# Wide attention: weights normalised on GpSimd ahead of their transposes, which follow the scores by three steps

### What does this kernel compute?

```
q = (xn @ Wq).reshape(b, n, H, DH).transpose(0, 2, 1, 3) * scale
k, v = (kv[..., :DH], kv[..., DH:])                 # one k and v for all heads
k = jnp.concatenate([nk, k], axis=1)                # the null key comes first
v = jnp.concatenate([nv, v], axis=1)
sim = jnp.einsum('bhid,bjd->bhij', q, k)
sim = sim + bias                                    # null column, then attn_bias
sim = jnp.where(causal_mask, neg, sim)
sim = jnp.where(mask_p[:, None, None, :], sim, neg)
attn = jax.nn.softmax(sim, axis=-1)
out = jnp.einsum('bhij,bjd->bhid', attn, v)
out = out.transpose(0, 2, 1, 3).reshape(b, n, INNER) @ Wo
```

### What was edited?

The sums are inverted after each step and not after each unit. GpSimd multiplies the weights of a step (both heads, and the null column where there is one) by the inverse in place. TensorE turns a step's weights once they have been normalised, three steps behind the scores where it was two. The spread inverse, its transposes (line 742), its copy (line 801) and the multiplication of the outputs are gone; the outputs are copied out of PSUM. The share of the null key is copied and not multiplied.

```diff
--- before.py
+++ after.py
@@ -553,6 +553,7 @@
 
 TILES = (3, 0, 2, 1)
 BIG = 3.0e38
+LAG = 3
 
 
 class TurnTable:
@@ -563,12 +564,10 @@
         self.place, self.engine, self.count, self.freed = {}, {}, {}, []
         self.done = [{"dve": 0, "act": 0}]
         for i in range(steps + TPB):
-            if 2 <= i < steps + 2:
-                s, qt = (i - 2) // TPB, TILES[(i - 2) % TPB]
+            if LAG <= i < steps + LAG:
+                s, qt = (i - LAG) // TPB, TILES[(i - LAG) % TPB]
                 for heads in head_groups(qt):
                     self.add((s, qt, heads[0]), "act" if (qt, heads[0]) in ((3, 1), (0, 0)) else "dve")
-            if i % TPB == 3 and i >= TPB + 3:
-                self.add((i // TPB - 1, "inverse"), "act")
 
     def add(self, block, engine):
         now = dict(self.done[-1])
@@ -608,14 +607,12 @@
         nmax = st.sb("nmax", [P, 2, TPB, 2])
         rsum = st.sb("rsum", [P, 2, TPB, 2])
         rinv = st.sb("rinv", [P, 2, TPB, 2])
-        spread = st.sb("spread", [P, 2, TPB, P])
-        inverse = st.sb("inverse", [P, 2, N])
         psS = st.ps("psS", [P, 4, N])
         psT = st.ps("psT", [P, 3, N])
         psO = st.ps("psO", [P, N])
-        s_out, negated, nulls_in, probs, t_out, t_dve, t_act, inv, spread_in, pv_out, o_in, bias_ready = (
+        s_out, negated, nulls_in, probs, t_out, t_dve, t_act, inv, normed, pv_out, o_in, bias_ready = (
             st.sem(x) for x in ("s_out", "negated", "nulls_in", "probs", "t_out", "t_dve", "t_act", "inv",
-                                "spread_in", "pv_out", "o_in", "bias_ready"))
+                                "normed", "pv_out", "o_in", "bias_ready"))
         weighed = st.sem("weighed")
         bias_in = [st.sem(f"bias_in{n}") for n in range(4)]
         t_in = {"dve": t_dve, "act": t_act}
@@ -670,17 +667,19 @@
                 pool.tensor_copy(S[:, s % 2, :, :, 0], nnull[:, b * TPB:(b + 1) * TPB, 2 * pair:2 * pair + 2])\
                     .then_inc(nulls_in, 1)
 
+            def normalise(i):
+                s, qt = step(i)
+                n = (qt + 1) * P
+                pool.wait_ge(inv, i + 1)
+                x = S[:, s % 2, qt, :, 1 - null:1 + n]
+                pool.tensor_tensor(x, x, rinv[:, s % 2, qt, :].unsqueeze(2).to_broadcast([P, 2, n + null]), ALU.mult)\
+                    .then_inc(normed, 1)
+
             def null_weight(s):
                 pair, b = unit(s)
-                pool.tensor_tensor(pnull[:, b * TPB:(b + 1) * TPB, 2 * pair:2 * pair + 2], S[:, s % 2, :, :, 0],
-                                   rinv[:, s % 2, :, :], ALU.mult).then_inc(weighed, 1)
-
-            def spread_inverse(s):
-                pool.wait_ge(inv, s + 1)
-                if s >= 2:
-                    pool.wait_ge(t_out, turns.place[s - 2, "inverse"] + 1)
-                r = rinv[:, s % 2, :, :].unsqueeze(2).unsqueeze(4).to_broadcast([P, TPB, per // 2, 2, span])
-                pool.tensor_copy(spread[:, s % 2, :, :].rearrange("p t (r h d) -> p t r h d", h=2, d=span), r)                    .then_inc(spread_in, 1)
+                pool.wait_ge(normed, TPB * (s + 1))
+                pool.tensor_copy(pnull[:, b * TPB:(b + 1) * TPB, 2 * pair:2 * pair + 2], S[:, s % 2, :, :, 0])\
+                    .then_inc(weighed, 1)
 
             if side is not None:
                 causal(0)
@@ -689,7 +688,8 @@
                 null_column(0)
                 null_column(1)
             for s in range(UNITS):
-                spread_inverse(s)
+                for i in range(TPB * s, TPB * (s + 1)):
+                    normalise(i)
                 if null:
                     null_weight(s)
                     if s + 2 < UNITS:
@@ -725,7 +725,7 @@
 
             def turn(i):
                 s, qt = step(i)
-                pe.wait_ge(probs, 2 * i + 2)
+                pe.wait_ge(normed, i + 1)
                 for heads in head_groups(qt):
                     k, col = bank((s, qt, heads[0])), 0
                     for h in heads:
@@ -734,13 +734,6 @@
                                                 C.ident[:, :])
                             col += P
                     last.then_inc(t_out, 1)
-
-            def turn_inverse(s):
-                pe.wait_ge(spread_in, s + 1)
-                k = bank((s, "inverse"))
-                for qt in range(TPB):
-                    last = pe.transpose(psT[:, k, qt * P:(qt + 1) * P], spread[:, s % 2, qt, :], C.ident[:, :])
-                last.then_inc(t_out, 1)
 
             def values(s, blocks):
                 pair, b = unit(s)
@@ -762,10 +755,9 @@
             for i in range(STEPS + 2 * TPB):
                 if i < STEPS:
                     scores(i)
-                if 2 <= i < STEPS + 2:
-                    turn(i - 2)
+                if LAG <= i < STEPS + LAG:
+                    turn(i - LAG)
                 if i % TPB == 3 and TPB < i < STEPS + TPB:
-                    turn_inverse(i // TPB - 1)
                     values(i // TPB - 1, (0,))
                 if i % TPB == 1 and i > 2 * TPB:
                     values(i // TPB - 2, (1, 2, 3))
@@ -794,23 +786,14 @@
                                        psT[:, k, 0:m * (qt + 1) * P].rearrange("p (h k q) -> p h k q", h=m, q=P),
                                        ACT.Copy).then_inc(t_act, 1)
 
-            def copy_inverse(s):
-                act.wait_ge(t_out, turns.place[s, "inverse"] + 1)
-                if s >= 2:
-                    act.wait_ge(o_in, s - 1)
-                act.activation(inverse[:, s % 2, :], psT[:, turns.place[s, "inverse"] % 3, :], ACT.Copy)\
-                    .then_inc(t_act, 1)
-
             load_table(act, st, ACT.Exp, C.ident[:, 0:1])
             for i in range(STEPS + TPB):
                 if i < STEPS:
                     exps(i, 0)
-                if 2 <= i < STEPS + 2:
-                    copy_turned(i - 2)
+                if LAG <= i < STEPS + LAG:
+                    copy_turned(i - LAG)
                 if i < STEPS:
                     exps(i, 1)
-                if i % TPB == 3 and i >= TPB + 3:
-                    copy_inverse(i // TPB - 1)
 
         @block.vector
         def _(dve):
@@ -840,17 +823,16 @@
                                         psT[:, k, 0:m * (qt + 1) * P].rearrange("p (h k q) -> p h k q", h=m, q=P))\
                             .then_inc(t_dve, 1)
 
-            def invert(s):
-                dve.wait_ge(probs, 2 * TPB * (s + 1))
-                dve.reciprocal(rinv[:, s % 2, :, :], rsum[:, s % 2, :, :]).then_inc(inv, 1)
+            def invert(i):
+                s, qt = step(i)
+                dve.wait_ge(probs, 2 * i + 2)
+                dve.reciprocal(rinv[:, s % 2, qt, :], rsum[:, s % 2, qt, :]).then_inc(inv, 1)
 
             def outputs(s):
                 pair, b = unit(s)
                 dve.wait_ge(pv_out, s + 1)
-                dve.wait_ge(t_act, turns.count[s, "inverse"])
                 r = slice(rows(pair, 0).start, rows(pair, 1).stop)
-                dve.tensor_tensor(qT[r, group(pair), b * N:(b + 1) * N], psO[r, :], inverse[r, s % 2, :], ALU.mult)\
-                    .then_inc(o_in, 1)
+                dve.tensor_copy(qT[r, group(pair), b * N:(b + 1) * N], psO[r, :]).then_inc(o_in, 1)
 
             if loads is not None:
                 loads.wait(dve)
@@ -858,10 +840,10 @@
                 if i < STEPS:
                     negate(i, 0)
                     negate(i, 1)
-                if 2 <= i < STEPS + 2:
-                    copy_turned(i - 2)
-                if i % TPB == 1 and TPB < i < STEPS + TPB:
-                    invert(i // TPB - 1)
+                if LAG <= i < STEPS + LAG:
+                    copy_turned(i - LAG)
+                if 1 <= i < STEPS + 1:
+                    invert(i - 1)
                 if i % TPB == 2 and i > 2 * TPB:
                     outputs(i // TPB - 2)
```

### Where does the old version spend its time?

How to read it: one execution, slowest core, us unless ns; L and a number is a source line. 1 busy time by engine, 2 the same in 40 slices (tenths; PEclk the granted TensorE clock), 3 DMA queues, 4 the chain that set the end, 5 groups by cost and what they waited for, 6 DMA issues and landing times. The chain is left out here.

```text
span 2355.1 us, 34787 instructions
## 1 busy us (share of the span) xinstructions
PE 1994.6 (85%) x11332; PEld 1091.7 (46%) x11332; DVE 1272.3 (54%) x3459; ACT 984.7 (42%) x2474; POOL 312.0 (13%) x484
## 2 busy tenths in 40 slices
PE   3799889969999766998588879978878786999698
PEld 2455545545563333555345534435445353555343
DVE  4677547636755463774656444354434435776243
ACT  1466246616633312663124423334434343565133
POOL 0010010001103200110020020024224130000000
PEclk8899979989999987999798889989999998899799
DMA  1620020012300002220000012100000006000121
GB/s 46 183 63 2 5 73 1 1 61 66 97 6 1 21 3 65 68 68 7 23 19 2 4 54 72 36 7 11 6 15 1 16 10 155 27 1 1 38 69 48
DMA packets 86000, 85.30 MB, mean 36 GB/s; under 512 B 23542, under 2 KB 62875, under 8 KB 85851
## 3 DMA queue, kind: packets, MB, share of 16 engines
q1 hardware_dynamic: 85850, 83.45, 12.4%
HBM read 82.71 MB, written 16.42 MB: 42 GB/s over the span
## 5 line engine op out<-in xcount | busy, mean ns | idle before, releaser
L117 ACT ACT_TABLE_LOAD x40 | 51.3, 1283 | 239.9 <-PEq L90 239.8
L781 ACT ACTIVATE l1b_at_S<-l1b_at_S,l1b_at_nmax 128x513 f32<-128x513 f32 (+3 forms) x128 | 71.1, 556 | 59.2 <-DVE l1b_at_nmax L825 46.7
L781 ACT ACTIVATE l0b_at_S<-l0b_at_S,l0b_at_nmax 128x513 f32<-128x513 f32 (+3 forms) x128 | 71.1, 556 | 57.2 <-DVE l0b_at_nmax L825 45.8
L825 DVE CUSTOM_DVE_ANT_0 l1b_at_S<-l1b_at_psS,l1b_at_bias,l1b_nnull 128x512 f32<-128x512 f32 (+3 forms) x128 | 65.1, 546 | 47.2 <-PE l1b_at_psS L715 37.9
L781 ACT ACTIVATE l3b_at_S<-l3b_at_S,l3b_at_nmax 128x513 f32<-128x513 f32 (+3 forms) x128 | 71.1, 557 | 45.7 <-DVE l3b_at_nmax L825 45.5
L781 ACT ACTIVATE l0c_at_S<-l0c_at_S,l0c_at_nmax 128x513 f32<-128x513 f32 (+3 forms) x128 | 71.1, 556 | 45.7 <-DVE l0c_at_nmax L825 45.6
L825 DVE CUSTOM_DVE_ANT_0 l0b_at_S<-l0b_at_psS,l0b_at_bias,l0b_nnull 128x512 f32<-128x512 f32 (+3 forms) x128 | 65.1, 546 | 45.8 <-PE l0b_at_psS L715 37.1
L781 ACT ACTIVATE l0a_at_S<-l0a_at_S,l0a_at_nmax 128x512 f32<-128x512 f32 (+3 forms) x128 | 71.0, 555 | 44.0 <-DVE l0a_at_nmax L825 44.0
L2217 DVE TENSOR_TENSOR l3f_x_hid<-l3f_x_a,l3f_x_cb 128x512 f32<-128x512 f32 x64 | 44.3, 693 | 78.2 <-ACT l3f_x_a L2198 77.1
L2217 DVE TENSOR_TENSOR l2f_x_hid<-l2f_x_a,l2f_x_cb 128x512 f32<-128x512 f32 x64 | 44.3, 693 | 77.9 <-ACT l2f_x_a L2198 76.6
L825 DVE CUSTOM_DVE_ANT_0 l0c_at_S<-l0c_at_psS,l0c_T,l0c_nnull 128x512 f32<-128x512 f32 (+3 forms) x128 | 65.0, 547 | 36.7 <-PE l0c_at_psS L715 36.7
(11 more groups left out here) (1129 smaller groups left out, 4853.9 us busy)
## 6 DMA issues: line engine op xcount, KB each, us to landing
bias_copies_l0c<-bias_table_l0c SPq DMA_DIRECT2D x1, 5112.0 KB, 25.5
bias_copies_l0a<-bias_table_l0a SPq DMA_DIRECT2D x1, 5112.0 KB, 26.6
bias_copies_l3b<-bias_table_l3b SPq DMA_DIRECT2D x1, 5112.0 KB, 26.5
l0c_T<-bias_copies_l0c SPq DMA_DIRECT2D x4, 1024.0 KB, 8.9
l0a_T<-bias_copies_l0a SPq DMA_DIRECT2D x4, 1024.0 KB, 8.6
l0b_at_bias<-in_fside_16xSxS SPq DMA_DIRECT2D x16, 256.0 KB, 3.6
l1b_at_bias<-in_fside_16xSxS SPq DMA_DIRECT2D x16, 256.0 KB, 3.7
l2f_x_w<-in_L_ffn_W SPq DMA_DIRECT2D x16, 256.0 KB, 3.0
```

What stands on the lines that cost most here:

```text
L117: act.activation(st.sb(f"table_{func.name}{n}", [P, 1])[:, :], x, func, scale=0.0)
L781: act.activation(x, x, ACT.Exp, bias=nmax[:, s % 2, qt, h:h + 1], scale=-1.0, accum_out=rsum[:, s % 2, qt, h:h + 1]).then_inc(probs, 1)
L825: dve.tensor_tensor_reduce(out=S[:, s % 2, qt, h, 1:1 + n], in0=psS[:, i % 2 * 2 + h, 0:n], in1=add, scale=-1.0, scalar=nnull[:, b * TPB + ...
```

### What were the times without the change?

| what | us |
|---|---|
| median of 3 runs | 2352.22 (2344.74 to 2359.57) |
| the profiled execution's own time | 2357.28 |
| its span | 2355.1 |
| PE, DVE, ACT, POOL busy | 1994.6, 1272.3, 984.7, 312.0 |
| line 825, DVE, l1b, all four widths | 65.1 in 128 instructions, mean 546 ns |
| line 781, ACT, l1b, all four widths | 71.1 in 128 instructions, mean 556 ns |

### Faster or slower?

Run time went up by 1.7%.

The changed kernel takes 2393.91 us (median of 5 runs, 2391.14 to 2404.19) where the kernel before took 2355.09 us beside it (5 runs, 2344.74 to 2359.57). The ratio is 1.0172, with a 95% interval of 1.0152 to 1.0193: slower by 1.7%, about 39 us. The profiled execution of the changed kernel is the longest of its five, 2404.19 us; what it shows of single stretches is read with that in mind.

A forecast was written before the change was run, and what follows sets the result against it. The prediction took a 9.1 us loop through TensorE, VectorE and GpSimd to bound each unit, so the saving goes uncollected; with 11 to 28 us for masks and about 1 us filling per pipeline it put about +20 us: 2370 us, range 2315 to 2400.

The forecast's parts named there:

- The sum: Whole kernel: the gains and costs of all stages together come to about +20 us.
- TensorE's list is full: Wide attentions: a unit takes 9.10 us of back-to-back TensorE work; removing the turned inverse saves 0.62 us, at most 50 us.
- the gain is not collected: l0c, l0a and l3b: the pipeline becomes bound by a loop at its old length, change 0 to +8 us together.
- a loop through GpSimd's product of the 384 keys: Each unit: TensorE 3.4 us, VectorE 4.1, GpSimd 1.46 and about 0.2 of handing over make 9.1 us.
- the extra step: Five pipelines: the added step of lag costs about 1 us to fill each.
- the masks stand ahead of the largest product: l0b and l1b: masking the next bias, 1.40 us on GpSimd, costs 0.9 to 2.3 us on 12 units, 11 to 28 us.
- The price of GpSimd's product: GpSimd's normalisation: 1.46 us for two heads of 384 keys, 1.88 for 512, 5.0 a unit, so GpSimd keeps up.
- The way to the other side: Quicker GpSimd product and hand-overs put the loop under TensorE's 8.5 us, masks hidden: about 2312 us; faster by over 1%: 0.22.

### Why was the prediction wrong: the direction held, one term was half its size, and one wait was misnamed?

The prediction was 2370 us, 18 us slower than before, in a range up to 2400; the kernel became 39 us slower, at 2393.9 us. The main cause is in the two stages l0b and l1b: GpSimd's masks of the next bias, with their wait for a load, stand ahead of the product that TensorE waits for. Moving them alone gave back 40.5 us. What follows takes the prediction point by point; a unit is a pair of heads in one batch, and each stage has 16.

**The sum.** Its terms were 0 to 8 us for the three stages without a loaded bias, 11 to 28 us for the two with one, and about 1 us of filling in each of five stages. They add up to 16 to 41 us, with a middle of 28.5, and not to the "about +20 us" that was written under them. So the forecast stood near the low end of its own terms.

**TensorE's list is full, and the turned inverse takes 0.62 us of a unit.** Right. When every wait behind the change was taken out (masks moved, outputs copied a step earlier), a unit of l0c fell from 9.00 to 8.43 us and the kernel to 2317.8 us, 1.6% below the kernel before. The gain was there to be had.

**In the three stages without a loaded bias the gain is not collected.** Right in size: l0c, l0a and l3b changed by +0.5, 0.0 and -0.3 us, where 0 to +8 together was forecast. The stated cause was wrong: this step of the prediction had the wrong wait. I had summed a loop through GpSimd's product of the 384 keys to 9.1 us. With that product cut from 1.47 to 0.61 us a unit of l0c stayed at 8.83 us. What holds the unit is a wait between TensorE and VectorE that the prediction did not have. TensorE's next product with the values writes the single PSUM bank of the outputs, and waits until VectorE has copied them out. VectorE's chain from the scores of 384 keys (two negations, a copy of turned weights, a reciprocal, the output copy) took 2.4 us in a unit of l0c and ended 0.19 us behind TensorE's own work of that time, and the product started 0.14 us later still. The turned inverse used to stand right there, and its 0.6 us covered the output work. Without it a wait of 0.33 us appeared. What was left of the gain, 0.16 us in a unit of l0c, made the time from its first scores to its last 2.0 us shorter, and the longer lag took that back: from the last scores to the last output copy l0c took 9.0 us before and 11.5 after, where I had put about 1 us on the extra step. With the masks moved, copying the outputs one step earlier, where VectorE stood idle 0.9 us, ended this wait and made each of the five stages another 5.7 to 7.0 us shorter.

**In the two stages with a loaded bias, the masks stand ahead of the largest product.** The mechanism was right, and the term was mis-sized: this is the step that put the time out. l0b and l1b became 24.1 and 24.5 us longer in the profiled run, where 11 to 28 us was forecast for both together. With nothing but the masks moved behind the second product of the next unit, both were back near their time before the change (161.3 and 163.1 us, against 160.6 and 162.5 before the change) and the kernel took 2353.4 us, level with the kernel before (ratio 0.9992, 0.9976 to 1.0008). So the masks' place accounts for all of the slowdown: it is worth 40.5 us by the medians, 3.4 us in each of 12 units where I had put 0.9 to 2.3. In the profiled run, the slowest of five, it was 48.6 us, 4.0 in each.

The term missed two things. The wait itself is longer: GpSimd reached the second head's mask 1.2 to 2.2 us before its load had landed in all but one of the twelve units (0.64 us in that one), then had 0.64 us of masking and 1.90 us of product to do. I had gone by one pair of masks of the kernel before that ran almost without a gap, and allowed for a later landing only as the upper end of the range; in eight of its twelve pairs there was a gap, up to 1.40 us. And TensorE fell to the lower clock level. Behind 3.24 us of idle its eight transposes took 1.97 us instead of 1.09, and the granted clock of the 5.8 us behind the idle time was 0.50. In six of the twelve units they took 1.93 to 1.97 us. Filler matmuls in the idle time kept them at 1.10 us or less in all twelve and gave back 8 us of the 40.5 by the medians (17.8 us between the two profiled runs; the profiled run of the changed kernel was the longest of five, so the share of the clock is not known better than that). The Trainium skill, "TensorE: Matmul & The Clock Gate", section "Part 1: The HAM clock gate", says that a monitor of how busy the engine has been sets its clock to either full or half rate. The trace agrees: the same eight transposes took 1.09 or 1.97 us in neighbouring units, and filler in the gap was enough to change which.

**The price of GpSimd's product.** Right: 1.47 and 1.90 us were measured for 770 and 1026 columns, where 1.46 and 1.88 had been worked out from the same product in another stage. The Trainium skill, "GPSIMD Engine Reference", section "Elementwise — side-by-side cycle accounting", has about 2.6 cycles an element for an addition of two tensors, whose inputs take turns at one read port; with the 1.2 GHz of its section "Specifications" that makes an estimate of 2.2 ns. The rows here give less, 1.67 ns an element from 258 to 1026 columns (0.62 us and 1.90), with a broadcast second input; for this product the measurement decides.

**The way to the other side.** The prediction said that quicker products and hand-overs would let its loop fall under TensorE's 8.5 us and bring 2312 us. Faster products alone did not: with all of them at about 0.6 us, and part of the normalisation left out for it, the kernel took 2359.8 us in a single run, and a unit of l0c stayed at 8.83 us. The 2317.8 us came from two changes of order at unchanged product times, so that it lies near 2312 says nothing for that path.

### What carries over to other kernels?

Before an instruction is taken off a full engine, look at what another engine was finishing in that time: here 0.6 us of transposes covered an output copy, and taking them away turned about half of their time into a wait, 0.33 us. Give an engine's new work a place in its list by what can hold up the item ahead of it, since a mask that waited 0.6 to 2.2 us for its load, ahead of a product that the bottleneck waits for, cost about 40 us here; and when two programs' orders are swapped in a test, ask first whether both items are needed by the same waiter.

### What did the runs show of the hardware?

A wait of 3.24 us on TensorE cost about 2.7 us more behind it: 1.97 against 1.09 us for eight transposes, 1.98 against 1.08 for the product with the values, and 1.90 against 1.02 for the scores of 512 keys, at a granted clock of 0.50. Of the twelve waits of 1.94 to 3.43 us ahead of these transposes nine were followed by slower work. Not every such wait did so at once or at all: in l1b one of 3.25 us was followed by transposes at 1.10 us and, 3 us on, by scores at 1.91; one of 2.84 us by transposes at 1.09 and scores at 1.02. GpSimd busy 85 of 143 us in l0c instead of 15 did not slow VectorE: its negations of l0c took 545 ns on average where they had taken 547.
